# Two pairs of input transfers joined, and the opening order of three engines rewritten, in a gated cross-attention block with a routed low-rank layer

## The chip, the cores and the metric

The kernel runs on the eight cores of one Trainium2 chip. Every core has the same program and its own four of the 32 batches, so no core waits for another. The time is the device time in microseconds of the slowest core. Each core has five instruction streams that run side by side and meet at semaphores: TensorE (PE, matrix products), VectorE (DVE), ScalarE (ACT), GpSimd (POOL) and SyncE (SP, which issues most transfers). An engine takes its instructions strictly in the order in which they are written, so an instruction that waits holds back all that stands behind it on that engine.

## The reference

```python
x = x + tanh(g_xattn) * xattn(layernorm(x), ctx_1024, Wq, Wk, Wv, Wskip)
x = x + tanh(g_ffn) * ffn(layernorm(x), A, B, Wr)

def xattn(up, down, Wq, Wk, Wv, Wskip):          # up: (32, 64, 512), down: (32, 64, 128)
    q, k, v = Wq @ up, Wk @ down, Wv @ down      # per batch, over the 64 channels
    attention = softmax(q.T @ k / 8, axis=-1)    # 512 x 128 per batch
    return Wskip @ up + v @ attention.T

def ffn(x, A, B, Wr):                            # 64 experts of rank 16, 16 chosen per row
    scores = x @ Wr.T
    G = softmax over the 16 largest scores, 0 elsewhere
    return 2 * sum over experts of G * (x A.T) B.T
```

## The kernel before

A core holds its four batches as two tiles of 128 rows by 512 columns, two batches of 64 channels in each; `t` is the tile, 0 or 1, and the names `x`, `xn`, `prob`, `max_made` and so on carry it as an index. The opening, up to about 21 us, is the attention of both tiles; behind it follow the products with the expert matrices A (`hidden`) and B (`project_first`, `project_last`), which occupy PE to the end. There is no scheduler: every engine's instructions stand in an order that is written out by hand, by calls of small functions, and the change is in that order.

The opening in the names of the code. DVE takes the moments of a tile's rows in two halves (`statistics`, L511) and joins them (`mean`, L518), POOL makes the reciprocal deviation (`deviation_x`, L286), and DVE normalizes the tile in two pieces of 128 and 384 columns (`normalize`, L522). Meanwhile PE multiplies the two weight matrices into one 64 x 64 product (L920), ACT copies it (`qk_product`), and PE turns it with the context `ctx[t]` into one matrix per tile (L929), which ACT copies to `g_bd` and `g_last`. The energies of a tile are then the product of `xn[t]` with that matrix: `energies_first` (L748) for tile 0 and `energies_last` (L762) for tile 1. Each tile's energies are handled in four units `u`: DVE takes the row maxima (`largest`, L526), ACT the exponentials of two 128-column parts, each with its sum (`exps`, L363), DVE the reciprocal of the sums (`reciprocals`, L538), and POOL, for one unit ACT (`divide_by_act`, L389) and for the last one DVE, the division. PE turns the quotients, ACT and DVE copy them back, and PE multiplies them with `v`.

Beside this chain stand `value` (L735, the product of context and value weights, copied by ACT in `copy_v`, L377), `make_skip_w` (L370 and L372, ACT), `skip` (L774, the product of `xn[t]` with the skip weights), and `keep_busy` (L914), which issues products of ones whose results are not used.

The weights `Wq` and `Wk` arrive with the context of tile 0 in one transfer to `qkc`; the context of tile 1 has its own, as have the halves of each tile of `x`. SP issues `qkc`, `ctx_last`, the second half of `x[1]` and `vs` (value and skip weights and the two gates), then A, Wr and B. ACT issues both halves of `x[0]` and the first half of `x[1]`.

Of the kernel before, what the change touches and what calls it, by code (L numbers as in the profile page):

```python
# [13 lines left out]
P = 128  # L14
# [10 lines left out]
def build_program(batches, C, N, M, K, RANK):  # L25

    TILES = batches * C // P
# [8 lines left out]
    nc = bass.Bass("TRN2", target_bir_lowering=False)  # L36

    def dram(name, shape, kind="ExternalInput"):
        return nc.dram_tensor(name, shape, F32, kind=kind).ap()

    x_d = dram("x", [TILES, P, N])
    ctx_d = dram("ctx", [P, M])
    qkc_d = dram("qkc", [P, 2 * C + M])
    vs_d = dram("vs", [P, 2 * P + 2])
    wr_d = dram("wr", [P, CHUNKS, K])
    a_d = dram("a", [GROUPS, P, CHUNKS, 2 * P])
# [7 lines left out]
    def sb(name, shape, dt=F32, offset=0):  # L54
        nonlocal used
        gap = (offset - used) % LINE
        if gap:
            stack.enter_context(nc.sbuf_tensor(f"gap_before_{name}", [P, gap // 4], F32))
        size = 4 * int(np.prod(shape[1:]))
        used += gap + -(-size // 32) * 32  # L60
        return stack.enter_context(nc.sbuf_tensor(name, shape, dt))
# [4 lines left out]
    def sem(name):  # L66
        return stack.enter_context(nc.semaphore(name))

    def sems(name, count=TILES):
        return [sem(f"{name}{n}") for n in range(count)]  # L70


    qkc = sb("qkc_sb", [P, 2 * C + M])
    wq, wk = (qkc[:, n * C:(n + 1) * C] for n in range(2))
    ctx_last = sb("ctx_sb", [P, M])
    ctx = [qkc[:, 2 * C:2 * C + M], ctx_last[:]]
    vs = sb("vs_sb", [P, 2 * P + 2])
    wv_bd, ws_bd = (vs[:, n * P:(n + 1) * P] for n in range(2))
    g_both = vs[:, 2 * P:2 * P + 2]
# [15 lines left out]
    x = per_tile("x_sb", [P, N + 1])  # L95
    stats = per_tile("stats", [P, 2, 6])
# [43 lines left out]
    bank = [stack.enter_context(nc.psum_tensor(f"bank{n}", [P, 512], F32)) for n in range(8)]  # L140
# [35 lines left out]


    x0_in = sems("x0_in", 2)
    x1_in = sems("x1_in", 2)
    ctx_in = sem("ctx_in")  # L180
    qk_in = sem("qk_in")
    vs_in = sem("vs_in")
    wr_in = sem("wr_in")
# [44 lines left out]
    ln1_step = sems("ln1_step")  # L228
# [22 lines left out]
    with stack, nc.Block() as block:  # L251

        @block.sync
        def _(sp):
            sp.dma_start(qkc[:], qkc_d).then_inc(qk_in, 16)
            sp.dma_start(ctx_last[:], ctx_d).then_inc(ctx_in, 16)
            sp.dma_start(x[1][:, N // 2:N], x_d[1, :, N // 2:N]).then_inc(x1_in[1], 16)
            sp.dma_start(vs[:], vs_d).then_inc(vs_in, 16)
            for s in range(2):
                chunks = slice(s * HALVES, (s + 1) * HALVES)  # L260
                sp.dma_start(a_raw[:, 0, chunks], a_d[0, :, chunks]).then_inc(a0_in[s], 16)
            sp.dma_start(wr_raw[:], wr_d).then_inc(wr_in, 16)
            for g in range(1, GROUPS):
                sp.dma_start(a_raw[:, g], a_d[g]).then_inc(a_in[g], 16)
            for g in range(GROUPS):
                sp.dma_start(b_raw[:, 2 * g:2 * g + 2], b_d[g]).then_inc(b_in[g], 16)

            for t in range(TILES):
                for n in range(2):
                    cols = slice(n * N // 2, (n + 1) * N // 2)  # L270
                    sp.wait_ge(result_made[t], n + 1)
                    sp.dma_start(out_d[t, :, cols], result[t][:, cols]).then_inc(stored, 16)
            sp.wait_ge(stored, 16 * 2 * TILES)
# [64 lines left out]
        def _(act):  # L338
            act.dma_start(x[0][:, 0:N // 2], x_d[0, :, 0:N // 2]).then_inc(x0_in[0], 16)
            act.dma_start(x[0][:, N // 2:N], x_d[0, :, N // 2:N]).then_inc(x0_in[1], 16)  # L340
            act.dma_start(x[1][:, 0:N // 2], x_d[1, :, 0:N // 2]).then_inc(x1_in[0], 16)
            nc.scalar.activation(table_warm[:], nc.const_aps.tensor(0.0, (P, 1), F32), ACT.Exp)

            def split_a(g):
# [14 lines left out]
            def exps(t, u):  # L359

                act.wait_ge(max_made[t], u + 1)
                for i in range(2):
                    w = nc.scalar.activation(unit(prob[t], t, u)[:, i], ps_e[t][u][:, i * M:(i + 1) * M], ACT.Exp,  # L363
                                             bias=unit(minus_max[t], t, u)[:, i:i + 1], accum_out=ps_e[t][u][:, 2 * M + i:2 * M + i + 1])
                w.then_inc(exp_made[t], 1)
# [8 lines left out]
            def copy_v():  # L374

                act.wait_ge(v_made, 1)
                nc.scalar.activation(v[:].rearrange("p t c -> p (t c)"), ps_v[:, 0:TILES * P], ACT.Copy,  # L377
                                     scale=tanh_g[:, 0:1]).then_inc(v_copied, 1)
# [78 lines left out]
            make_skip_w()  # L457
            exps(0, 1)
            exps(0, 2)
            exps(0, 3)  # L460
            copy_v()
            divide_by_act()
            exps(1, 0)
            exps(1, 1)
# [37 lines left out]
        def _(dve):  # L502
# [1 line left out]
            for n in range(COLUMNS_COPIED):  # L504
                nc.vector.tensor_copy(copied_zero[:, n:n + 1], nc.const_aps.tensor(0.0, (P, 1), F32))

            def statistics(t):

                for s in range(2):
                    dve.wait_ge((x0_in if t == 0 else x1_in)[s], 16)  # L510
                    nc.vector.bn_stats(stats[t][:, s, :], x[t][:, s * N // 2:(s + 1) * N // 2]).then_inc(ln1_step[t], 1)  # L511

            def mean(t):

                dve.wait_ge(ln1_step[t], 1)
                nc.vector.tensor_scalar(stats[t][:, 0, 2:3], stats[t][:, 0, 2:3], EPS * N, None, ALU.add).then_inc(ln1_step[t], 1)
                dve.wait_ge(ln1_step[t], 3)
                nc.vector.bn_aggr(mean_var[t][:], stats[t][:].rearrange("p s f -> p (s f)")).then_inc(ln1_step[t], 1)  # L518

            def normalize(t, cols=slice(0, N)):  # L520
                dve.wait_ge(rstd_made[t], 1)
                nc.vector.tensor_scalar(xn[t][:, cols], x[t][:, cols], mean_var[t][:, 0:1], rstd[t][:], ALU.subtract, ALU.mult).then_inc(xn_made[t], 1)  # L522

            def largest(t, u):
                dve.wait_ge(e_made[t], u + 1 if t == 0 else u // 2 + 1)
                nc.vector.tensor_reduce(unit(minus_max[t], t, u), ps_e[t][u][:, 0:2 * M].rearrange("p (i m) -> p i m", m=M),  # L526
                                        axis=AX_X, op=ALU.max, negate=True).then_inc(max_made[t], 1)
# [8 lines left out]
            def reciprocals(t, u):  # L536
                dve.wait_ge(exp_made[t], u + 1)
                nc.vector.reciprocal(unit(prob_rec[t], t, u), ps_e[t][u][:, 2 * M:2 * M + 2]).then_inc(rec_made[t], 1)  # L538
# [118 lines left out]
                nc.vector.tensor_tensor(result[t][:, cols], ps_out[t][n], signed_x1[t][:, cols],  # L657
                                        ALU.add if x1_sign[t][n] > 0 else ALU.subtract).then_inc(result_made[t], 1)

            statistics(0)  # L660
            mean(0)
            normalize(0, slice(0, P))
            normalize(0, slice(P, N))
            largest(0, 0)
            statistics(1)
            largest(0, 1)
            mean(1)
            largest(0, 2)
            reciprocals(0, 0)
            largest(0, 3)  # L670
            normalize(1, slice(0, P))
            normalize(1, slice(P, N))
            reciprocals(0, 1)
            reciprocals(0, 2)
            reciprocals(0, 3)
            largest(1, 0)
            largest(1, 1)
            largest(1, 2)
            largest(1, 3)
# [45 lines left out]
        def _(pe):  # L725
# [6 lines left out]
            def value(t):  # L732
                if t == 0:
                    pe.wait_ge(vs_in, 16)
                w = nc.tensor.matmul(ps_v[:, t * P:(t + 1) * P], ctx[t], wv_bd, start=True, stop=True)  # L735
                if t == TILES - 1:
                    w.then_inc(v_made, 1)
# [29 lines left out]
            def skip(t, s):  # L767

                pe.wait_ge(skip_w_made, 1)
                if (t, s) == (1, 0):  # L770

                    pe.wait_ge(rec_made[0], 4)
                cols = slice(s * N // 2, (s + 1) * N // 2 + t * s)
                nc.tensor.matmul(ps_y[t][s], skip_w[:], xn[t][:, cols], start=t > 0 or s == 0, stop=False)  # L774
# [136 lines left out]
            def keep_busy(count, unused):  # L911

                for _ in range(count):
                    nc.tensor.matmul(unused[:, 0:P], ones, ones, start=True, stop=True)  # L914
# [7 lines left out]
            keep_busy(8, bank[7])  # L922
            pe.wait_ge(qk_made, 1)
            for t in range(TILES):
                if t == 1:
                    pe.wait_ge(ctx_in, 16)
                for b in range(2):
                    own = slice(b * C, (b + 1) * C)
                    w = nc.tensor.matmul(ps_g[t][own, 0:M], qk_product[own, :], ctx[t][own, :], start=True, stop=True)  # L929
                w.then_inc(g_made[t], 1)  # L930
            keep_busy(14, bank[7])
            for q in range(CHUNKS):
                energies_first(q)
            pe.wait_ge(constants_made, 4)
            value(0)
            value(1)
            keep_busy(6, bank[7])
            skip(0, 0)
            skip(0, 1)
            keep_busy(4, bank[3])  # L940
            energies_last(0)
            energies_last(1)
            energies_last(2)
            energies_last(3)
            skip(1, 1)
# [91 lines left out]
```

## Time and profile before

| what | value |
|---|---|
| three timed runs, median (lowest to highest) | 49.24 us (48.9 to 50.13) |
| profiled execution, its own time | 48.77 us |
| span of the slowest core (core 4) in it | 47.2 us |
| spans of all cores | 46.8 to 47.2 us |
| share of the span: PE, DVE, ACT, POOL | 91%, 62%, 58%, 41% |
| granted TensorE clock, by core | 0.994 to 1.000 |

The span runs from a core's first instruction to its last; the 1.57 us between it and the execution's own time lie around it and are not in the trace. All later times count from the start of the span of the core named, core 4 unless another is named. PE's share is high partly because `keep_busy` fills it and because the ends of its products are modelled, so it does not by itself say that PE is the bound in the opening.

### The profile page before, as it was taken

What the parts mean: (1) busy time and instruction counts of PE and PEld (TensorE: products, weight loads), DVE (VectorE), ACT (ScalarE), POOL (GpSimd) and SP (SyncE); (2) the same over time, 40 slices, a digit from 0 to 9 for tenths busy, and PEclk for the clock granted to TensorE, in tenths of its full rate; (3) what the DMA queues carried; (4) which work ended last, traced back from release to release, by engine and by line L of the source; (5) the groups of instructions that cost most, each with busy time, mean ns of one, the idle gap of its engine ahead of it and who ended that gap; (6) DMA issues with size and microseconds to landing.
All of it is one profiled execution on the core that took longest, in us unless ns stands there. A gap on an engine that the chain in (4) does not pass through costs nothing.

```text
span 47.2 us, 1212 instructions; the slowest of 8 cores (46.8 to 47.2 us)
## 1 busy us (share of the span) xinstructions
PE 43.1 (91%) x339; PEld 37.3 (79%) x339; DVE 29.1 (62%) x105; ACT 27.2 (58%) x78; POOL 19.3 (41%) x30
## 2 busy tenths in 40 slices
PE   0999998999999999899999999999999999999700
PEld 0997886887876555679999999999888779999500
DVE  0803425998699754995879995999998406030120
ACT  0093160599999979789999999699942000000000
POOL 2300040031959497082589999303998000000000
PEclk9999999999999999999999999999999999999999
DMA  0389878999999999720000000000000000412003
GB/s 0 27 252 207 151 173 286 301 308 371 364 288 330 312 330 302 260 121 28 3 0 0 14 0 0 0 0 0 7 0 7 0 14 0 174 49 105 6 4 107
DMA packets 3031, 5.79 MB, mean 123 GB/s; under 512 B 336, under 2 KB 1872, under 8 KB 3024
## 3 DMA queue, kind: packets, MB, share of 16 engines
q1 hardware_dynamic: 2592, 5.31, 36.0%
q10 hardware_dynamic: 432, 0.39, 2.9%
q8 instruction: 3, 0.05, 0.4%
q14 instruction: 4, 0.03, 0.2%
HBM read 5.18 MB, written 0.52 MB: 121 GB/s over the span
## 4 chain that ended last, share of the span: by engine, by line
PE 76%; DMA 8%; DVE 4%; issue 3%; POOL 1%; ACTq 1%; DVEq 0%; POOLq 0%
PE bank L875 8%; DMA x_sb<-x 8%; PE bank L889 8%; PE bank L880 8%; PE bank L729 8%; PE bank L730 8%; PE bank L728 8%; PE bank L774 5%; PE bank L748 4%; PE bank L818 4%; PE bank L788 3%; PE bank L762 2%; PE bank L845 2%; PE bank L827 2%; PE bank L806 2%
## 5 line engine op out<-in xcount | busy, mean ns | idle before, releaser
L914 PE MATMUL bank<-const-bfloat16-1.0 128*128 128x128 bf16 x67 | 6.7, 269 | 1.1 <-PEq L36 1.1
L728 PE MATMUL bank<-b_hi,hgt_hi 128*128 128x256 f32 (+1 forms) x24 | 7.6, 316 | 0.0
L729 PE MATMUL bank<-b_lo,hgt_hi 128*128 128x256 f32 (+1 forms) x24 | 7.6, 316 | 0.0
L730 PE MATMUL bank<-b_hi,hgt_lo 128*128 128x256 f32 (+1 forms) x24 | 7.6, 316 | 0.0
L914 PEld LDWEIGHTS bank<-const-bfloat16-1.0 128*128 128x128 bf16 x67 | 5.7, 123 | 1.5 <-issue 1.2
L363 ACT ACTIVATE prob<-bank,minus_max 128x128 f32<-128x128 f32 x16 | 5.2, 402 | 1.6 <-DVE minus_max L526 1.6
L657 DVE TENSOR_TENSOR result<-bank,signed_x 128x256 f32<-128x256 f32 x4 | 1.6, 423 | 6.4 <-PE bank L730 6.4
L303 POOL TENSOR_TENSOR a_lo<-a_raw,a_hi 128x512 fp32r<-128x512 f32 x4 | 5.1, 1292 | 0.0
L307 POOL TENSOR_TENSOR b_lo<-b_raw,b_hi 128x512 fp32r<-128x512 f32 x3 | 3.8, 1295 | 2.7 <-ACT b_hi L357 2.7
L730 PEld LDWEIGHTS bank<-b_hi,hgt_lo 128*128 128x128 f32 x24 | 4.5, 188 | 0.4
L728 PEld LDWEIGHTS bank<-b_hi,hgt_hi 128*128 128x128 f32 x24 | 4.5, 188 | 0.4
L729 PEld LDWEIGHTS bank<-b_lo,hgt_hi 128*128 128x128 f32 x24 | 4.5, 188 | 0.4
L889 PE MATMUL bank<-xft_hi,a_lo 128*128 128x256 f32 x32 | 4.7, 282 | 0.0
L875 PE MATMUL bank<-xft_hi,a_hi 128*128 128x256 f32 x32 | 4.7, 282 | 0.0
L880 PE MATMUL bank<-xft_lo,a_hi 128*128 128x256 f32 x32 | 4.5, 282 | 0.0
L286 POOL TENSOR_TENSOR rstd<-mean_var,minus_half 128x1 f32<-128x1 f32 x2 | 1.1, 550 | 7.8 <-DVE mean_var L518 7.8
L296 POOL TENSOR_TENSOR prob_n<-prob,prob_rec 128x256 f32<-128x256 f32 x6 | 3.6, 613 | 1.6 <-DVE prob_rec L538 1.5
L875 PEld LDWEIGHTS bank<-xft_hi,a_hi 128*128 128x128 f32 x32 | 4.1, 188 | 0.2 <-issue 0.2
L357 ACT ACTIVATE b_hi<-b_raw 128x1024 fp32r<-128x1024 f32 x4 | 4.2, 1049 | 0.0
L889 PEld LDWEIGHTS bank<-xft_hi,a_lo 128*128 128x128 f32 x32 | 4.1, 188 | 0.0
L880 PEld LDWEIGHTS bank<-xft_lo,a_hi 128*128 128x128 f32 x32 | 4.0, 188 | 0.0
L312 POOL TENSOR_TENSOR a_lo<-a_raw,a_hi 128x512 fp32r<-128x512 f32 x2 | 2.6, 1284 | 2.4 <-DVE xf L569 1.7
(105 smaller groups left out, 85.7 us busy)
## 6 DMA issues: line engine op xcount, KB each, us to landing
b_raw<-b SPq DMA_DIRECT2D x4, 512.0 KB, 13.1
a_raw<-a SPq DMA_DIRECT2D x3, 512.0 KB, 9.8
a_raw<-a SPq DMA_DIRECT2D x2, 256.0 KB, 8.3
out<-result SPq DMA_DIRECT2D x4, 128.0 KB, 1.8
x_sb<-x ACTq DMA_DIRECT2D x3, 128.0 KB, 3.8
vs_sb<-vs SPq DMA_DIRECT2D x1, 129.0 KB, 5.6
qkc_sb<-qkc SPq DMA_DIRECT2D x1, 128.0 KB, 2.9
x_sb<-x SPq DMA_DIRECT2D x1, 128.0 KB, 5.6
```

The lines of the kernel that those rows point to most:

```text
L296: nc.gpsimd.tensor_tensor(unit(prob_n[t], t, u), unit(prob[t], t, u), unit(prob_rec[t], t, u).unsqueeze(2).to_broadcast([P, 2, M]), ALU.mu ...
L303: nc.gpsimd.tensor_tensor(a_lo[:, g, chunks], a_raw[:, g, chunks], a_hi[:, g, chunks].bitcast(F32), ALU.subtract).then_inc(a_lo_made, 1)
L307: nc.gpsimd.tensor_tensor(b_lo[:, j], b_raw[:, j], b_hi[:, j].bitcast(F32), ALU.subtract).then_inc(b_lo_made, 1)
L357: nc.scalar.activation(b_hi[:, own], b_raw[:, own], ACT.Copy).then_inc(b_hi_made, 1)
L363: w = nc.scalar.activation(unit(prob[t], t, u)[:, i], ps_e[t][u][:, i * M:(i + 1) * M], ACT.Exp, bias=unit(minus_max[t], t, u)[:, i:i + 1] ...
L728: nc.tensor.matmul(dst, hi_l, hi_r, start=start, stop=False)
L729: nc.tensor.matmul(dst, hi_l, lo_r, start=False, stop=False)
L730: return nc.tensor.matmul(dst, lo_l, hi_r, start=False, stop=stop)
L875: nc.tensor.matmul(dst, a_hi[:, g, c, own], xft_hi[:, c], start=n == 0 and c == 0, stop=False)
L880: nc.tensor.matmul(dst, a_hi[:, g, c, own], xft_lo[:, c], start=False, stop=False)
L889: w = nc.tensor.matmul(dst, a_lo[:, g, c, own], xft_hi[:, c], start=False, stop=n == 1 and c == CHUNKS - 1)
L914: nc.tensor.matmul(unused[:, 0:P], ones, ones, start=True, stop=True)
```

## The change

The context of tile 1 joins the `qkc` transfer, which grows from 256 to 384 columns (128 to 192 KB), and the two halves of `x[1]` become one transfer of 512 columns (256 KB) that SP issues second. A transfer fewer is issued by SP and one fewer by ACT, and the product with the second context no longer has a wait of its own.

SP's first transfers, before:

```order
L255 DMA qkc_sb<-qkc 128x256
L256 DMA ctx_sb<-ctx 128x128
L257 DMA x_sb1<-x 128x256
L258 DMA vs_sb<-vs 128x258
L261 DMA a_raw<-a 128x512 x2
```

SP's first transfers with the change:

```order
L252 DMA qkc_sb<-qkc 128x384
L253 DMA x_sb1<-x 128x512
L254 DMA vs_sb<-vs 128x258
L257 DMA a_raw<-a 128x512 x2
L258 DMA wr_raw<-wr 128x256
```

The second row is gone, its bytes are in the first, and all that stood behind it is issued one place earlier.

On DVE, from the normalizing of tile 0 to the first maxima of tile 1, before (the digit behind a name is the tile, behind `bank` the PSUM bank):

```order
L522 TENSOR_SCALAR xn0<-x_sb0,mean_var0,rstd0 128x384
L526 TENSOR_REDUCE minus_max0<-bank0 128x2
L511 BN_STATS stats1<-x_sb1 128x6 x2
L526 TENSOR_REDUCE minus_max0<-bank1 128x2
L516 TENSOR_SCALAR stats1<-stats1 128x1
L518 BN_AGGR mean_var1<-stats1 128x2
L526 TENSOR_REDUCE minus_max0<-bank2 128x2
L538 RECIPROCAL prob_rec0<-bank0 128x2
L526 TENSOR_REDUCE minus_max0<-bank6 128x2
L522 TENSOR_SCALAR xn1<-x_sb1,mean_var1,rstd1 128x128
L522 TENSOR_SCALAR xn1<-x_sb1,mean_var1,rstd1 128x384
```

The same stretch of DVE with the change:

```order
L519 TENSOR_SCALAR xn0<-x_sb0,mean_var0,rstd0 128x384
L508 BN_STATS stats1<-x_sb1 128x6 x2
L523 TENSOR_REDUCE minus_max0<-bank0 128x2
L513 TENSOR_SCALAR stats1<-stats1 128x1
L515 BN_AGGR mean_var1<-stats1 128x2
L523 TENSOR_REDUCE minus_max0<-bank1 128x2
L523 TENSOR_REDUCE minus_max0<-bank2 128x2
L519 TENSOR_SCALAR xn1<-x_sb1,mean_var1,rstd1 128x128
L519 TENSOR_SCALAR xn1<-x_sb1,mean_var1,rstd1 128x384
L523 TENSOR_REDUCE minus_max0<-bank6 128x2
L535 RECIPROCAL prob_rec0<-bank0 128x2
```

The two statistics of tile 1 now stand ahead of tile 0's first maximum, its joined moments ahead of the second, and its normalizing ahead of the fourth maximum and the first reciprocal. One reciprocal of tile 0 also moves behind the first maximum of tile 1.

On PE, from tile 0's last energies to tile 1's last ones, before:

```order
L748 MATMUL bank6<-g_bd,xn0 128x256
L735 MATMUL bank5<-vs_sb,qkc_sb 128x128
L735 MATMUL bank5<-vs_sb,ctx_sb 128x128
L914 MATMUL bank7<-const-bfloat16-1.0 128x128 x6
L774 MATMUL bank7<-xn0,skip_w 128x256 x2
L914 MATMUL bank3<-const-bfloat16-1.0 128x128 x4
L762 MATMUL bank3<-g_last,xn1 128x128
L762 MATMUL bank4<-g_last,xn1 128x128
```

The same stretch of PE with the change:

```order
L747 MATMUL bank6<-g_bd,xn0 128x256
L913 MATMUL bank3<-const-bfloat16-1.0 128x128 x10
L734 MATMUL bank5<-vs_sb,qkc_sb 128x128 x2
L773 MATMUL bank7<-xn0,skip_w 128x256
L761 MATMUL bank3<-g_last,xn1 128x128
L761 MATMUL bank4<-g_last,xn1 128x128
L761 MATMUL bank3<-g_last,xn1 128x128
L761 MATMUL bank4<-g_last,xn1 128x128
L773 MATMUL bank7<-xn0,skip_w 128x256
```

The ten products of ones stand together ahead of the values, and tile 0's second skip product has moved from ahead of tile 1's energies into their middle. On ACT one instruction moves: `copy_v` goes from behind tile 0's fourth exponentials to ahead of them.

```diff
-    qkc = sb("qkc_sb", [P, 2 * C + M])
+    qkc = sb("qkc_sb", [P, 2 * C + 2 * M])
-    ctx_last = sb("ctx_sb", [P, M])
-    ctx = [qkc[:, 2 * C:2 * C + M], ctx_last[:]]
+    ctx = [qkc[:, 2 * C + t * M:2 * C + (t + 1) * M] for t in range(TILES)]
...
             sp.dma_start(qkc[:], qkc_d).then_inc(qk_in, 16)
-            sp.dma_start(ctx_last[:], ctx_d).then_inc(ctx_in, 16)
-            sp.dma_start(x[1][:, N // 2:N], x_d[1, :, N // 2:N]).then_inc(x1_in[1], 16)
+            sp.dma_start(x[1][:, 0:N], x_d[1]).then_inc(x1_in, 16)
...
-            act.dma_start(x[1][:, 0:N // 2], x_d[1, :, 0:N // 2]).then_inc(x1_in[0], 16)
...
             exps(0, 2)
+            copy_v()
             exps(0, 3)
-            copy_v()
...
             for t in range(TILES):
-                if t == 1:
-                    pe.wait_ge(ctx_in, 16)
                 for b in range(2):
...
             pe.wait_ge(constants_made, 4)
+            keep_busy(10, bank[3])
             value(0)
             value(1)
-            keep_busy(6, bank[7])
             skip(0, 0)
-            skip(0, 1)
-            keep_busy(4, bank[3])
             energies_last(0)
             energies_last(1)
+            skip(0, 1)
             energies_last(2)
```

## Rows read from the trace of the kernel before

**Rows 1.** The chain that ended last, core 4: start us, us, what

```profile
1.50 3.80 DMA x_sb<-x
...
7.48 1.97 PE bank L748 x8
```

**Rows 2.** ACT in order of time, core 4: start us, us, what, [idle before]

```profile
8.78 0.37 ACT L363 ACTIVATE prob<-bank,minus_max 128x128 f32<-128x128 f32 x1 [1.61 <-DVE minus_max L526]
...
11.82 0.56 ACT L377 ACTIVATE v<-bank,tanh_g 128x256 f32<-128x256 f32 x1
12.17 0.79 ACT L389 ACTIVATE prob_n<-prob,prob_rec 128x128 f32<-128x128 f32 x2
12.87 0.37 ACT L363 ACTIVATE prob<-bank,minus_max 128x128 f32<-128x128 f32 x1
...
15.29 0.76 ACT L352 ACTIVATE a_hi<-a_raw 128x512 fp32r<-128x512 f32 x1
```

**Rows 3.** DVE in order of time, core 4

```profile
6.99 0.73 DVE L522 TENSOR_SCALAR xn<-x_sb,mean_var,rstd 128x128 f32<-128x128 f32 x2 [0.81 <-POOL rstd L286]
8.26 0.42 DVE L526 TENSOR_REDUCE minus_max<-bank 128x2 f32<-128x256 f32 x1 [0.53 <-PE bank L748]
8.60 0.74 DVE L511 BATCH_NORM_STATS2 stats<-x_sb 128x6 f32<-128x256 f32 x2
9.26 0.41 DVE L526 TENSOR_REDUCE minus_max<-bank 128x2 f32<-128x256 f32 x1
...
9.83 0.21 DVE L518 BATCH_NORM_AGGREGATE mean_var<-stats 128x2 f32<-128x12 f32 x1
...
10.85 0.73 DVE L522 TENSOR_SCALAR xn<-x_sb,mean_var,rstd 128x128 f32<-128x128 f32 x2
...
12.35 1.42 DVE L526 TENSOR_REDUCE minus_max<-bank 128x2 f32<-128x256 f32 x4
```

**Rows 4.** PE in order of time, core 4

```profile
4.17 0.48 PE L920 MATMUL bank<-qkc_sb 64*64 64x64 f32 x4
...
4.58 1.04 PE L914 MATMUL bank<-const-bfloat16-1.0 128*128 128x128 bf16 x8
...
6.35 0.99 PE L914 MATMUL bank<-const-bfloat16-1.0 128*128 128x128 bf16 x14
...
10.26 1.10 PE L774 MATMUL bank<-xn,skip_w 128*128 128x256 f32 x4
...
11.52 1.16 PE L762 MATMUL bank<-g_last,xn 64*128 64x128 f32 x16
```

**Rows 5.** Issues on SP and ACT in order of time, core 4

```profile
1.06 0.38 SPq L255 DMA_DIRECT2D qkc_sb<-qkc  x1
...
1.49 0.42 SPq L256 DMA_DIRECT2D ctx_sb<-ctx  x1
...
1.96 0.43 SPq L257 DMA_DIRECT2D x_sb<-x  x1
1.99 0.45 ACTq L341 DMA_DIRECT2D x_sb<-x  x1
```

**Rows 6.** Transfers by line, core 4: count, KB each, median us from issue to landing

```profile
qkc_sb<-qkc SPq DMA_DIRECT2D x1, 128.0 KB, 2.9
x_sb<-x SPq DMA_DIRECT2D x1, 128.0 KB, 5.6
...
ctx_sb<-ctx SPq DMA_DIRECT2D x1, 64.0 KB, 3.6
```

**Rows 7.** The tile x_sb on core 4: its four transfers

```profile
DMA to landing us min/median/max: 3.1/4.7/5.7
```

**Rows 8.** The eight fillers of Rows 4 on core 5

```profile
4.74 0.64 PE L914 MATMUL bank<-const-bfloat16-1.0 128*128 128x128 bf16 x8
```

**Rows 9.** The list of cores: span, mean granted TensorE clock

```profile
core 6: 46.8 us, clock 1.000
```

**Rows 10.** DVE in order of time, core 6: the first maximum

```profile
7.88 0.42 DVE L526 TENSOR_REDUCE minus_max<-bank 128x2 f32<-128x256 f32 x1 [0.53 <-PE bank L748]
```

More of the change, by code:

```diff
@@ L41, in build_program @@
     x_d = dram("x", [TILES, P, N])
-    ctx_d = dram("ctx", [P, M])
-    qkc_d = dram("qkc", [P, 2 * C + M])
+    qkc_d = dram("qkc", [P, 2 * C + 2 * M])
     vs_d = dram("vs", [P, 2 * P + 2])
@@ L178, in build_program @@
     x0_in = sems("x0_in", 2)
-    x1_in = sems("x1_in", 2)
-    ctx_in = sem("ctx_in")
+    x1_in = sem("x1_in")
     qk_in = sem("qk_in")
@@ L505, in _, with statistics @@
                 nc.vector.tensor_copy(copied_zero[:, n:n + 1], nc.const_aps.tensor(0.0, (P, 1), F32))
[L507 to L511, printed above, removed]
+            def statistics(t, s):
+                if t == 0:
+                    dve.wait_ge(x0_in[s], 16)
+                elif s == 0:
+                    dve.wait_ge(x1_in, 16)
+                nc.vector.bn_stats(stats[t][:, s, :], x[t][:, s * N // 2:(s + 1) * N // 2]).then_inc(ln1_step[t], 1)
             def mean(t):
@@ L658, in finish @@
                                         ALU.add if x1_sign[t][n] > 0 else ALU.subtract).then_inc(result_made[t], 1)
-            statistics(0)
+            statistics(0, 0)
+            statistics(0, 1)
             mean(0)
@@ L663, in _ @@
             normalize(0, slice(P, N))
+            statistics(1, 0)
+            statistics(1, 1)
             largest(0, 0)
-            statistics(1)
+            mean(1)
             largest(0, 1)
-            mean(1)
             largest(0, 2)
-            reciprocals(0, 0)
-            largest(0, 3)
             normalize(1, slice(0, P))
             normalize(1, slice(P, N))
+            largest(0, 3)
+            reciprocals(0, 0)
             reciprocals(0, 1)
             reciprocals(0, 2)
+            largest(1, 0)
             reciprocals(0, 3)
-            largest(1, 0)
             largest(1, 1)
@@ L1029 @@
             "x": np.ascontiguousarray(x[own].reshape(tiles, P, N)),
-            "ctx": np.ascontiguousarray(ctx[own].reshape(tiles, P, M)[1]),
-            "qkc": np.ascontiguousarray(np.concatenate([qk, ctx[own].reshape(tiles, P, M)[0]], axis=1)),
+            "qkc": np.ascontiguousarray(np.concatenate([qk, *ctx[own].reshape(tiles, P, M)], axis=1)),
             "vs": vs, "wr": wr, "a": a, "b": b,
```

## The prediction

> **What bounds the kernel now.** I read four views of the opening, the part that the change touches. The chain of waits comes first. It runs from the landing of tile 0's second half at 1.50 + 3.80 = 5.30 us through statistics and normalizing to the first energies at 7.48 [rows 1], and from there on it names PE alone to the end. The reader should distrust that middle: an engine that is filled with products of ones looks busy, and the chain follows it.
>
> The second view is ACT in order of time. Its first exponentials start at 8.78, after 1.61 us of waiting for the first row maximum; from there down to 15.29 no row of ACT has an idle time in brackets, so it worked through 6.51 us [rows 2]. The exponentials of tile 1 begin at 12.87, which is 0.09 before the two divisions of 12.17 + 0.79 = 12.96 end: they begin when ACT is free. Everything behind them (the last reciprocal, the last division, turning, attention, the second tile's sums, and then the products with A and B) is paced by these exponentials.
>
> The third view is DVE: it idles 0.53 us before the first maximum at 8.26, and what ends that wait is PE's first energies [rows 3]. The fourth is PE, where tile 1's energies stand at 11.52, behind both skips of tile 0 (1.10 us from 10.26) and four fillers [rows 4]. So PE and DVE do hold tile 1's energies back; ACT could not have used them sooner. The bound of the opening is **ACT's unbroken run, and its start is set by the first maximum.** That the end follows this start one for one shows across cores: core 6 has its first maximum at 7.88 and a span of 46.8 [rows 9, 10], core 4 has 8.26 [rows 3] and 47.2, 0.38 and 0.4 us apart.
>
> **Tile 1's energies come earlier.** On DVE the joined moments of tile 1 end their wait for other work: they start at 9.83 and its normalizing at 10.85 [rows 3], 1.02 later, with POOL's reciprocal deviation in between. With the change they stand directly behind the first maximum, 0.34 after its start (8.60 - 8.26), and the step of 0.25 before the join, so near 8.9, and the normalized tile can begin near 9.9 instead of 10.85. On PE one skip of half of 1.10 us is still ahead of the energies, and the skip weights are not made earlier, so the energies start near 10.26 + 0.55 = 10.8 instead of 11.52, and the first maximum of tile 1 near 11.6 instead of 12.35. Up to 0.7 us earlier, then. On ACT, however, exactly the same instructions stand between the first exponentials and tile 1's: four pairs of exponentials, the gate and skip weights, the copy of v and two divisions, 12.87 - 8.78 = 4.09 us [rows 2]. The copy of v only changes place with the fourth pair; it needs the values, which with six fillers were through PE by 10.26 and with four more, at 0.13 each at most (1.04 for eight), are by 10.8 [rows 4], while ACT, one pair of some 0.6 earlier, takes the copy at about 11.2. The fourth pair then starts at 11.2 + (12.17 - 11.82) = 11.6, and its maximum, put behind the normalizing, is done near 9.9 + 0.73 + 0.41 = 11.0. **Gain: 0**, and what is late next is ACT itself. If ACT's cover were gone, the edit would be worth the 0.7.
>
> **Tile 1's statistics ahead of the first maximum.** They take 9.26 - 8.60 = 0.66 us of DVE. The normalizing that they now follow ends at 6.99 + 0.73 = 7.72, and the next instruction can start some 0.08 before that (the statistics start at 8.60 behind a maximum that ends at 8.68). So 7.64 + 0.66 = 8.30 instead of 8.26: the idle 0.53 us hides them but for **0.04** [rows 3]. That cover holds only if x[1] has landed by 7.6. Before, its SP half was issued at 1.96 and took 5.6, landing at 7.56; its ACT half, issued at 1.99, is the slowest of the four and took 5.7, landing at 7.69 [rows 5 to 7]. The joined transfer is issued at about 1.49, so as slow as the slowest it lands at 7.2. The bounds: landed in time, nothing; landed at 7.69 as now, with 0.21 from landing to start (3.96 to 4.17, PE's below) and 0.66, the first maximum is at 8.56, a loss of 0.30. I take nothing. Behind that wait DVE's whole opening now queues, the first maximum too.
>
> **The joined weights and context.** This is the step that can cost. The first real product on PE needs only the weights, which land at 1.06 + 2.9 = 3.96; PE starts it at 4.17. The context, issued 0.43 later, took 3.6 [rows 4 to 6]. Joined, weights and context land together. No row shows a transfer of 192 KB at that place. Its bounds are 2.9 and 3.6 us after the issue at 1.06, if the added bytes cost nothing or as much as they do behind the weights now: a delay of 0 to 0.7. An earlier landing than 2.9 is excluded, since the same bytes and more are moved. I take 0.4, nearer the middle than either end, as one row is of fewer bytes and the other of the last bytes of the same 192 KB.
>
> How much of it reaches the maximum is read on PE. Behind the first product stand eight fillers, the two G products and fourteen fillers, in one row of work that ends at 6.35 + 0.99 = 7.34; the energies start at 7.48, when normalized x is there [rows 1, 4]. The slack is 0.14. So 0.4 late gives 0.26, with 0 and 0.56 as the ends. The G product of tile 1 no longer waits by itself, but it stood behind tile 0's and did not idle; nothing is won there.
>
> The Trainium skill's page "DMA: Bandwidth & Descriptors" ("Anatomy of one DMA") has a fixed part per transfer and then bytes at 436 GB/s; worked out from it, an estimate, 64 KB more are 0.15 us, and by that the sum would be about 0 in place of 0.26. Whether the trace agrees is open, since the smaller context took longer from issue to landing than the weights did.
>
> **The issue slots.** SP's later transfers (values, A, Wr, B) are issued one place, 0.43 to 0.47, earlier. Their first user on ACT starts A at 15.29 without a wait [rows 2], so that is worth nothing; ACT's freed slot is worth nothing either, as ACT waits for the first maximum much later. Should the values be late instead, PE's ten fillers stand ahead of them, not behind.
>
> **The sum.** The first maximum waits for the latest of DVE (8.30) and PE (8.26 + 0.26 = 8.52); 8.52 it is, 0.26 later, and ACT's run and the end with it. On the profiled execution that is 48.77 + 0.26 = 49.03. That execution is 0.47 below the median of the three runs, 49.24, so on the median's footing it is **49.5 us**. The bounds of the costs are 0 and 0.56, 49.2 to 49.8. About 2%, 1 us, is what a measurement of this kernel can tell from no change.
>
> **The rivals.** (1) *The earlier energies pay.* If ACT's run has slack that its rows do not show, the 0.7 us come through: 48.5. For it speaks that the chain of waits names PE and not ACT between 7.48 and 15 us; against it the missing idle time on ACT. Chance 0.12.
>
> (2) *The opening slips into the lower clock, slower.* The place is the eight and fourteen fillers ahead of the energies. On core 4 the eight took 1.04 us, on core 5 0.64 [rows 4, 8], though the granted clock reads 1.00 on both; the 0.4 more looks like TensorE's lower level (1.2 GHz) holding longer after its start. If late weights leave PE idle for 0.7 and the lower level is then still held through the fourteen, these grow from 0.99 by some 0.7 (0.05 each, as 0.40 over eight), and the energies start 0.56 + 0.7 = 1.26 late: 50.5. It decides, against a time within 2%, once the start is about 1 us late on one core, since the slowest sets the time. Against it: from 6.35 on core 4's fillers take 0.07 each (0.99 for fourteen), where they took 0.13 (1.04 for eight). Chance 0.12.
>
> (3) *The joined transfers speed up the opening.* The Trainium skill's page "DMA: Bandwidth & Descriptors" ("Rules for kernel authors") tells to coalesce many small transfers into one. As a mechanism here: with two transfers fewer in the first 2 us, tile 0's second half lands sooner and the slowest core's first maximum falls to core 6's, 7.88 in place of 8.26 [rows 3, 10], or 48.9. Against it: the bytes ahead of x[0] on the shared engines do not change. Chance 0.08.
>
> (4) *The edit is neutral*: the joined transfer lands within the slack and the statistics hide, which is the low end of the forecast, and is counted in it.
>
> **How the numbers follow.** The forecast has 0.68, the rivals 0.12, 0.12 and 0.08. The likeliest case gives 49.5, alone within 49.2 to 49.8. The range leaves out 2 in 10: down to 48.6 it takes in rival 3 and nearly rival 1, up to 50.4 nearly rival 2. Faster by over 2% (below 48.26) needs rival 1 and a favourable landing together, 0.04; slower by over 2% (above 50.22) is rival 2 with what a late x[1] may add, 0.12; within 2% is the rest, 0.84.
>
> **What would show it.** Right: tile 1's energies on PE start before 11 while the first exponentials on ACT start between 8.8 and 9.3; ACT has no idle row from there to its first A conversion, still about 6.5 us later; the first real product on PE starts between 4.2 and 4.9. Wrong: tile 1's exponentials start less than 4.09 us after tile 0's, or ACT waits for a maximum in between, or the first maximum is held by x[1]'s landing; and a first maximum earlier than 8.26 on the slowest core would void the sum from its first term.

## The result: slower by 8%, and the profile after

The change measured 53.05 us (52.73 to 53.91, six runs) against 49.69 us (48.9 to 50.88) for the kernel before on the same chips: a ratio of **1.079, 95% interval 1.071 to 1.088**. The forecast was 49.5 us, with a range to 50.4. The profiled execution took 52.94 us, the one before 48.77. Ratios here and below count only runs in the faster of the two states into which the executions of every kernel here fall; of the experiments below e6, e7 and e9 have one such run each (49.30, 51.50 and 49.16 us, beside 49.1 for the kernel before), so they have no ratio, and of the profiles of these three and of e4 and e5, which show slow runs, only the opening is read.

The list of cores comes first: the change has spread them over 3.5 us, where they lay within 0.4.

```profile
core 2: 51.4 us, clock 1.000
...
core 6: 47.9 us, clock 1.000
core 7: 51.1 us, clock 0.967
```

DVE in order of time on core 2, now the slowest, against [rows 3]:

```profile
4.83 0.43 DVE L508 BATCH_NORM_STATS2 stats<-x_sb 128x6 f32<-128x256 f32 x1 [2.63 <-DMA x_sb<-x]
7.57 0.43 DVE L508 BATCH_NORM_STATS2 stats<-x_sb 128x6 f32<-128x256 f32 x1 [2.32 <-DMA x_sb<-x]
...
9.17 0.73 DVE L519 TENSOR_SCALAR xn<-x_sb,mean_var,rstd 128x128 f32<-128x128 f32 x2 [0.80 <-POOL rstd L282]
...
10.96 0.42 DVE L523 TENSOR_REDUCE minus_max<-bank 128x2 f32<-128x256 f32 x1 [0.40 <-PE bank L747]
```

The second statistics belong to **tile 0**, whose transfers the change did not touch. They wait 2.32 us for x. Before, core 4 began to normalize at 6.99 [rows 3], 1.60 after these statistics, which puts them at 5.39; now they start at 7.57, 2.18 later, and normalizing follows 1.60 behind them again.

Core 4, the slowest before, shows this delay by itself, since its energies still take 1.97 us. Its second statistics start at 7.79 instead of 5.39, its first maximum at 10.70 instead of 8.26, and its span is 49.5 instead of 47.2:

```profile
7.79 0.43 DVE L508 BATCH_NORM_STATS2 stats<-x_sb 128x6 f32<-128x256 f32 x1 [2.03 <-DMA x_sb<-x]
...
10.70 0.41 DVE L523 TENSOR_REDUCE minus_max<-bank 128x2 f32<-128x256 f32 x1
```

Where the bytes went shows in the DMA view cut off at 4 us: queue, packets, MB, share of 16 engines; q1 is SP's queue, q10 ACT's. First core 4 of the kernel before, then core 2 of the change.

```profile
q1 hardware_dynamic: 288, 0.20, 25.4%
q10 hardware_dynamic: 234, 0.22, 15.5%
```

```profile
q1 hardware_dynamic: 185, 0.28, 27.7%
q10 hardware_dynamic: 142, 0.13, 9.4%
```

Both moved the same total, 0.42 and 0.41 MB, and in both SP's queue was somewhat ahead in packets (1.23 and 1.30 to ACT's one). What changed is the size of SP's packets: rows of 1.5 and 2 KB beside ACT's rows of 1 KB. Of tile 0's 0.26 MB only half was in by 4 us. The same view from 3 to 6 us shows the sharing with both queues at work, again core 4 of the kernel before, then core 2 of the change:

```profile
q1 hardware_dynamic: 386, 0.29, 51.7%
q10 hardware_dynamic: 356, 0.32, 38.3%
```

```profile
q1 hardware_dynamic: 253, 0.40, 55.5%
q10 hardware_dynamic: 230, 0.21, 35.2%
```

The total is 0.61 MB in both and the packets stand at 1.08 and 1.10 to one, while ACT's share of the bytes falls from 0.32 to 0.21 MB; even shares of the bytes would have left it 0.30. **The two queues take turns by packets, so the queue with the longer rows takes the bytes.** The Trainium skill's page "DMA: Bandwidth & Descriptors" ("Queues, rings and completion order") says that an engine goes round its queues at packet boundaries; the nearly even counts agree, where a packet of this view is about one row (142 for 0.13 MB). Its rule to coalesce many small transfers ("Rules for kernel authors"), rival 3's, went the other way here: the joined transfers took the bandwidth from the one transfer that everything waits for.

PE on core 2, against [rows 4]:

```profile
4.69 0.48 PE L919 MATMUL bank<-qkc_sb 64*64 64x64 f32 x4 [0.45 <-DMA qkc_sb<-qkc]
...
7.12 1.67 PE L913 MATMUL bank<-const-bfloat16-1.0 128*128 128x128 bf16 x14
...
9.66 3.75 PE L747 MATMUL bank<-g_bd,xn 128*128 128x256 f32 x8 [0.86 <-DVE xn L519]
```

The fourteen fillers took 1.67 us instead of 0.99, and tile 0's energies 3.75 instead of 1.97 [rows 1, 4]. Cores 1 and 7 have 3.19 and 3.26, the other five 1.97. The fillers tell two cases apart. On core 2 they were slow already, behind a first product that waited for the weights until 4.69; on cores 1 and 7 they took 0.99, and only the energies behind the wait for x are slow. Core 1:

```profile
6.94 0.99 PE L913 MATMUL bank<-const-bfloat16-1.0 128*128 128x128 bf16 x14
9.70 3.19 PE L747 MATMUL bank<-g_bd,xn 128*128 128x256 f32 x8 [1.77 <-DVE xn L519]
```

There the granted clock shows it, in the table of stretches (us, PE, PEld, DVE, ACT and POOL busy, granted clock, DMA share, GB/s):

```profile
9.00:10.00 1.00, 0.30 (x2) 0.30 (x2) 0.79 (x3) 0.00 (x0) 0.10 (x1) 1.00 0.93 294
10.00:11.00 1.00, 1.00 (x5) 0.77 (x4) 0.99 (x4) 0.00 (x0) 0.00 (x0) 0.64 1.03 377
11.00:12.00 1.00, 1.00 (x4) 0.82 (x3) 0.62 (x2) 0.88 (x6) 0.55 (x1) 0.50 1.09 369
...
14.00:15.00 1.00, 1.00 (x10) 0.67 (x10) 0.00 (x0) 0.51 (x2) 0.94 (x2) 1.00 0.94 332
```

0.50 is the lower of the two levels, 1.2 GHz; PE had idled 1.77 us ahead of these energies, until its wait for normalized x ended. On core 2 the column reads 1.00 throughout; that its clock was low too is argued from the durations (0.12 us a filler against 0.07), not shown.

Slow energies starve ACT. Its rows with a wait on core 2, and the end of its run, against [rows 2]:

```profile
11.48 0.37 ACT L358 ACTIVATE prob<-bank,minus_max 128x128 f32<-128x128 f32 x1 [3.76 <-DVE minus_max L523]
...
14.85 0.47 ACT L372 ACTIVATE v<-bank,tanh_g 128x256 f32<-128x256 f32 x1 [0.77 <-PE bank L734]
...
16.88 0.37 ACT L358 ACTIVATE prob<-bank,minus_max 128x128 f32<-128x128 f32 x1 [0.34 <-DVE minus_max L523]
...
19.30 0.76 ACT L347 ACTIVATE a_hi<-a_raw 128x512 fp32r<-128x512 f32 x1
```

On core 6, where PE kept its clock, the run has no wait:

```profile
9.53 0.37 ACT L358 ACTIVATE prob<-bank,minus_max 128x128 f32<-128x128 f32 x1 [2.86 <-DVE minus_max L523]
...
15.91 0.87 ACT L347 ACTIVATE a_hi<-a_raw 128x512 fp32r<-128x512 f32 x1
```

**The sum on the slowest core.** The first maximum is at 10.96 instead of 8.26, 2.70 later: 2.18 from tile 0's second half, and the other 0.52 between normalizing and maximum (1.79 against 1.27), from the slow energies. ACT's run takes 7.82 instead of 6.51, 1.31 more. Together 4.01 of the 4.2 us by which the span grew (51.4 against 47.2).

### The profile page after: what moved, and what is told of

It is laid out like the page before. It is cut to its first block, busy times and chain, and to the rows that moved or that the text cites. A ratio compares the mean times of both kernels' runs of the same rounds, so it can differ in the third digit from the quotient of the medians.

```text
span 51.4 us, 1208 instructions; the slowest of 8 cores (47.9 to 51.4 us)
## 1 busy us (share of the span) xinstructions
PE 46.2 (90%) x339; PEld 39.4 (77%) x339; DVE 29.0 (56%) x105; ACT 27.5 (54%) x78; POOL 19.3 (37%) x30
## 4 chain that ended last, share of the span: by engine, by line
PE 74%; DMA 12%; DVE 4%; issue 3%; POOL 1%; ACTq 1%; DVEq 0%; POOLq 0%
DMA x_sb<-x 12%; PE bank L874 8%; PE bank L888 7%; PE bank L879 7%; PE bank L747 7%; PE bank L729 7%; PE bank L727 7%; PE bank L728 7%; PE bank L773 4%; PE bank L817 4%; PE bank L787 3%; PE bank L761 3%; PE bank L844 2%; PE bank L826 2%; PE bank L913 2%
## 5 line engine op out<-in xcount | busy, mean ns | idle before, releaser
L913 PE MATMUL bank<-const-bfloat16-1.0 128*128 128x128 bf16 x67 | 7.5, 296 | 1.1 <-PEq L36 1.1
L913 PEld LDWEIGHTS bank<-const-bfloat16-1.0 128*128 128x128 bf16 x67 | 6.6, 139 | 1.9 <-issue 1.7
L299 POOL TENSOR_TENSOR a_lo<-a_raw,a_hi 128x512 fp32r<-128x512 f32 x4 | 5.1, 1291 | 0.0
L523 DVE TENSOR_REDUCE minus_max<-bank 128x2 f32<-128x256 f32 x8 | 3.3, 420 | 2.9 <-PE bank L761 2.0
L747 PE MATMUL bank<-g_bd,xn 128*128 128x256 f32 x8 | 3.8, 651 | 0.9 <-DVE xn L519 0.9
L508 DVE BATCH_NORM_STATS2 stats<-x_sb 128x6 f32<-128x256 f32 x4 | 1.6, 420 | 4.9 <-DMA x_sb<-x 4.9
```

The lines of the kernel that those rows point to most:

```text
L299: nc.gpsimd.tensor_tensor(a_lo[:, g, chunks], a_raw[:, g, chunks], a_hi[:, g, chunks].bitcast(F32), ALU.subtract).then_inc(a_lo_made, 1)
L747: nc.tensor.matmul(ps_e[0][q][:, 0:2 * M], xn[0][:, q * P:(q + 1) * P], g_bd[:].rearrange("p b m -> p (b m)"), start=True, stop=True).then ...
```

## The experiments

The theory after the result: (a) SP's longer rows hold tile 0's second half back, and (b) PE's wait for it costs the clock. The rivals: the new orders cost the time; the joined weights do; a joined x[1] does, wherever it stands. Below, "second half" is the start of tile 0's second statistics, as median (and span) over the eight cores; where one row holds both statistics, its start is taken. The kernel before has 5.1 (4.8 to 5.4), the change 7.2 (6.1 to 7.8).

**e1, e2, e11: orders or transfers.** e1 is the change with the four transfers of before, e2 the orders of before with the joined transfers, and e11 is e1 with one more edit:

```diff
+            largest(0, 0)
             statistics(1, 0)
             statistics(1, 1)
-            largest(0, 0)
```

> The four input transfers as before, with the new orders on DVE, ACT and PE. Theory (the joined x[1], issued beside x[0]'s second half, holds that half back, and PE's longer wait for it then costs its clock): x[0]'s second half starts its statistics at 4.7 to 5.4 us on all cores again, tile 0's energies take under 2.0 us, and the time is that of before, ratio 0.99 to 1.01. Rival (the orders themselves cost, since statistics of tile 1 stand ahead of the first maximum and the fillers ahead of the values): ratio 1.04 or more, with the energies of tile 0 starting near 7.5 and ACT idle in its run of exponentials.

> The two joined transfers with the orders of before. Theory (transfers): x[0]'s second half starts its statistics at 6 to 7.8 us, as with the whole change, and the ratio is 1.06 to 1.09. Rival (orders): the ratio is 0.99 to 1.02, and x[0]'s lateness is made up elsewhere.

> The new orders with the transfers of before (as in the first experiment), but the two statistics of tile 1 back behind the first maximum. Theory (in the first experiment the first maximum stood 0.4 to 1.0 us later than PE's energies needed, since the statistics ahead of it waited for x[1]): the first maximum starts 0.8 us after tile 0's energies on every core and the ratio falls from 1.02 to 0.99 to 1.01. Rival (the 1.02 came from PE's late start alone): the maximum is no earlier against the energies, ratio 1.01 to 1.03.

Measured: e1 1.022 (1.004 to 1.039), second half 5.1 (4.4 to 5.7); e2 **1.070** (1.059 to 1.081), second half 7.4 (5.8 to 8.0); e11 1.005 (1.002 to 1.008), second half 5.5. So the transfers carry the loss. The orders gain nothing by themselves. e1's small loss has two parts. In its profile three cores (0, 2, 4) have energies of 2.4 to 2.7 us behind weights that landed late, and others have a first maximum that waits for x[1] through the statistics ahead of it. On core 3, DVE and then PE:

```profile
7.89 0.75 DVE L513 BATCH_NORM_STATS2 stats<-x_sb 128x6 f32<-128x256 f32 x2 [1.13 <-DMA x_sb<-x]
8.56 0.41 DVE L528 TENSOR_REDUCE minus_max<-bank 128x2 f32<-128x256 f32 x1
```

```profile
6.81 1.94 PE L752 MATMUL bank<-g_bd,xn 128*128 128x256 f32 x8
```

The maximum stands 1.75 behind the start of the energies, where before it was 0.78 (8.26 - 7.48 in [rows 1, 3]): 0.97 lost. In e11 the distance is about 0.78 on every core. How e1's 2% divides between the two parts is not settled: the three cores with slow energies are the slowest of that profile (48.9 to 49.0), and e11's profile, in which PE's first product starts by 4.49 on every core, has no such core.

**e3, e5, e6: where x[1] stands, and in what rows.** e3 gives the joined x[1] to ACT behind x[0]; e5 leaves it on SP as the third transfer, with the contexts in two transfers as before; e6 has it on SP in two halves of 1 KB rows.

```diff
# e3
-            sp.dma_start(x[1][:, 0:N], x_d[1]).then_inc(x1_in, 16)
+            act.dma_start(x[1][:, 0:N], x_d[1]).then_inc(x1_in, 16)
# e5
+            sp.dma_start(ctx_last[:], ctx_d).then_inc(ctx_in, 16)
             sp.dma_start(x[1][:, 0:N], x_d[1]).then_inc(x1_in, 16)
...
# e6
-            sp.dma_start(x[1][:, 0:N], x_d[1]).then_inc(x1_in, 16)
+            for s in range(2):
+                cols = slice(s * N // 2, (s + 1) * N // 2)
+                sp.dma_start(x[1][:, cols], x_d[1, :, cols]).then_inc(x1_in[s], 16)
...
```

> The whole change, but ACT issues the joined x[1] as its third transfer, behind both halves of x[0], and SP no longer issues it. Theory (it is x[1]'s place in time, beside x[0]'s second half, that holds that half back): the second half's statistics start at 4.7 to 5.5 us and the first maximum at 8.0 to 8.6 on all cores, ratio 0.99 to 1.02. Rival (that x[1] is one transfer of 2 KB rows, wherever it is issued): x[0]'s second half or x[1] itself lands 1 us or more late, ratio 1.04 or more. Second rival (the joined weights and context cost it): PE's first product starts at 4.5 to 5.2 and the energies follow it late, ratio 1.02 to 1.04 with x[0] in time.

> The new orders; weights and context of tile 0, and the context of tile 1, in two transfers as before; the joined x[1] on SP as its third. Theory of rows (the transfers of SP and ACT are served row by row in turn, 128 rows each, so what counts for x[0] is how many KB SP's first 256 rows hold: 192 KB before, 448 KB with the change, 192 KB here): x[0]'s second half starts its statistics at 4.4 to 5.7 us. Theory of the joined transfer (256 KB of x[1] in one piece near the start crowd x[0] out whatever stands ahead of them): 6.0 us or later. Either way the first maximum also waits for x[1]'s landing, so the ratio is 1.02 to 1.05 by the first and 1.06 or more by the second.

> The whole change, but x[1] comes in two halves of 1 KB rows, one behind the other, both from SP. Theory of rows: SP's first 256 rows hold 192 + 128 = 320 KB, between before (192) and the change (448), so x[0]'s second half starts its statistics about half as late: 5.0 to 6.5 us, ratio 1.03 to 1.05. Theory of the joined transfer's bytes: the same 448 KB stand beside x[0] as in the whole change, and the statistics start at 6.1 to 7.8 us again, ratio 1.07 to 1.08.

Measured: e3 1.080 (1.061 to 1.099), second half 6.5 (5.9 to 6.9), and x[1] so late that the first maximum waits for it, at 10.1 to 12.2. My theory of the time, x[1] issued too early, fell here: with x[1] out of the way SP's queue brings the joined weights, the values and A in its place, and ACT's queue is as badly off. The transfers of x on ACT, by size and us to landing, on core 2:

```profile
x_sb<-x ACTq DMA_DIRECT2D x2, 128.0 KB, 4.4
x_sb<-x ACTq DMA_DIRECT2D x1, 256.0 KB, 7.4
```

That is what the turns by rows were then proposed for, and e5 and e6 tested them. e5: **1.004** (0.998 to 1.010), second half 5.4 (one core 6.8). The joined x[1] does no harm once 256 shorter rows stand ahead of it. The ratio of 1.02 to 1.05 that I expected was a miss: x[1] held the first maximum back by 0.5 and 0.3 us, and on two cores only. e6: second half 5.8 (4.7 to 6.9), between the two, as the 320 KB of SP's first 256 rows lie between 192 and 448. The DMA view cut off at 4 us, e5 on core 0, then e6 on core 1:

```profile
q1 hardware_dynamic: 271, 0.21, 27.2%
q10 hardware_dynamic: 248, 0.23, 16.3%
```

```profile
q1 hardware_dynamic: 229, 0.28, 27.6%
q10 hardware_dynamic: 167, 0.15, 11.1%
```

**e7, e10: longer rows for tile 0 itself.** e7 is the change, e10 the kernel before, each with x[0] in one transfer:

```diff
-            act.dma_start(x[0][:, 0:N // 2], x_d[0, :, 0:N // 2]).then_inc(x0_in[0], 16)
-            act.dma_start(x[0][:, N // 2:N], x_d[0, :, N // 2:N]).then_inc(x0_in[1], 16)
+            act.dma_start(x[0][:, 0:N], x_d[0]).then_inc(x0_in, 16)
...
```

> The whole change, with tile 0 of x as one transfer of 2 KB rows too. Theory of rows: x[0] needs only 128 turns then, in which SP moves its 192 KB of weights and contexts and nothing of x[1]; its statistics start at 4.6 to 5.7 us, and the ratio is 1.00 to 1.04, the rest being PE's start and x[1]'s landing. Theory of the joined transfer's bytes: x[0] is as late as with the change, 6 us or later, ratio 1.06 or more.

> The kernel before, with tile 0 of x as one transfer of 2 KB rows and nothing else changed. Theory of rows: x[0] comes sooner, at the weights' cost: its statistics start at 4.2 to 5.0 us where they ended at 4.8 to 5.4, and the weights land up to 0.5 us later, PE's first product starting at 4.2 to 4.9; ratio 0.99 to 1.02. Theory without turns by rows (bytes in order of issue): x[0] lands where its second half did, 4.8 to 5.4, and the weights as before; ratio 1.00.

Measured, for both halves together: e7 4.5 to 5.7 on seven cores and 7.0 on one; e10 1.034 (1.028 to 1.040), worse than expected, with 4.1 to 5.7 (median 4.9, hardly earlier than the 5.1 of the kernel before). In e7 SP's transfers are those of the change, and x[0]'s rows have grown. The same view at 4 us on e7's core 1 shows all of x[0] in, in 143 packets:

```profile
q1 hardware_dynamic: 178, 0.27, 25.8%
q10 hardware_dynamic: 143, 0.26, 19.8%
```

This is what turns by packets foretell, but it does not test them alone: the second half is also issued 0.44 us earlier than in the change, ahead of x[1]. The packet counts from 3 to 6 us remain the more direct evidence. e7 and e10 also show the price: now the weights or the contexts are late (weights 3.1 to 5.6 us after issue in e7, 2.8 to 4.0 in the change), PE starts late, and on three cores each the fourteen fillers take 1.67 or 1.68 us and tile 0's energies 2.0 to 3.2.

**e4, e12: the clock by itself.** e4 is the change with more fillers ahead of tile 0's energies, e12 the kernel before with none:

```diff
# e4
-            keep_busy(14, bank[7])
+            keep_busy(30, bank[7])
# e12
-            keep_busy(14, bank[7])
```

> The whole change, with 30 in place of 14 products of ones ahead of tile 0's energies, so that PE idles less while x[0]'s second half is late. Theory (on the cores where tile 0's energies take 3.2 to 3.75 us, PE had idled ahead of them and was back at the lower clock): the energies take 2.0 us on all cores, ACT's run from first exponentials to A's first conversion falls from 7.9 to about 6.5 us on those cores, and the time falls by 1 to 1.4 us against the whole change, ratio to the kernel before 1.05 to 1.06. Rival (those energies are slow for another reason, such as the late transfers): they stay at 3.2 us or more and the ratio at 1.08.

> The kernel before without the 14 products of ones ahead of tile 0's energies; the transfers are untouched. Theory (a PE that idles ahead of the energies is back at, or still at, the lower clock when they come): PE idles 0.8 to 1.8 us ahead of them, they start at 7.1 to 7.5 as before, but on three or more cores they take 2.4 to 3.8 us in place of 1.97, ACT's run grows by up to 1.4 us there, and the ratio is 1.02 to 1.04. Rival (the slow energies of the change came from the transfers' lateness alone): they take under 2.0 us, ratio 0.99 to 1.01.

Measured: e4 1.063 (1.039 to 1.086), with tile 0 as late as in the change (7.0) and energies of 1.97 us on seven cores, 3.10 on one. Energies on core 2, grouped by line (count, busy us, mean ns, idle before), the change and then e4:

```profile
L747 PE MATMUL bank<-g_bd,xn 128*128 128x256 f32 x8 | 3.8, 651 | 0.9 <-DVE xn L519 0.9
```

```profile
L747 PE MATMUL bank<-g_bd,xn 128*128 128x256 f32 x8 | 2.0, 388 | 1.9 <-DVE xn L519 1.9
```

e12: 1.023 (1.017 to 1.030) with the transfers untouched. Its profile has one core, not three, with slow energies, and the others have them as before; core 6, then core 0:

```profile
7.16 3.55 PE L748 MATMUL bank<-g_bd,xn 128*128 128x256 f32 x8 [0.49 <-ACT g_bd L452]
```

```profile
6.90 1.97 PE L748 MATMUL bank<-g_bd,xn 128*128 128x256 f32 x8 [1.10 <-DVE xn L522]
```

So a lost clock ahead of tile 0's energies costs 2% by itself, since one core of eight is enough. How much of the change's loss it makes is not settled by e4's time, whose interval overlaps that of the change. Nor is the wait right ahead of the energies the cause on every core: with the thirty fillers core 2 waited longer (1.9 us against 0.9) and was quick, its fillers having run at 0.06 us each behind a first product at 4.29. Core 0 of e12 idled longer than core 6 and was not slowed: the idle time in one row does not foretell which core loses its clock.

**e8, e9: a version to beat both.** e8 is the kernel before with the query and key weights alone in the first transfer and both contexts in the second; e9 adds x[0] in one transfer.

```diff
-    qkc = sb("qkc_sb", [P, 2 * C + M])
+    qkc = sb("qkc_sb", [P, 2 * C])
-    ctx_last = sb("ctx_sb", [P, M])
+    ctx_both = sb("ctx_sb", [P, TILES * M])
...
```

> The kernel before with another cut of the same early bytes: the query and key weights alone in the first transfer (64 KB), both contexts in the second (128 KB); x and all orders as before. Theory of rows: the weights land 0.2 to 0.5 us earlier, PE's first product starts at 4.2 us on all cores, tile 0's energies take under 2.0 us, x[0] is as before, and the time is at or a little below that of before, ratio 0.98 to 1.00. Rival (the weights' landing has nothing to do with what else is in their transfer): PE's first product starts at 4.2 to 5.0 as before, ratio 0.99 to 1.01.

> A version meant to beat both: the orders of before and x[1] in its two transfers, but the query and key weights alone in the first transfer (64 KB), both contexts in the second (128 KB), and tile 0 of x in one transfer of 2 KB rows. Theory of rows: by 4 us both queues have moved some 0.42 MB in every run so far, and weights and x[0] are 0.32 MB, so both are in before the slow stretch from 4 to 6 us; x[0]'s statistics start at 4.2 to 4.9 us on most cores, the first maximum at 7.4 to 8.1, ratio 0.98 to 1.00. Rival (what lands in the slow stretch then is the contexts, and PE waits for them instead): the G products start at 5.8 us or later on some cores, the energies with them, ratio 1.00 to 1.03.

Measured: e8 1.028 (1.021 to 1.034). The weights did come sooner (PE's first product at 4.0 to 4.2 on all cores), but tile 0's second half came at 5.8, and the slowest core of the profile, core 2 at 48.9, waited for the contexts: its products with them start at 6.15, its fillers take 1.68 and its energies 2.71. The first 256 rows of SP hold the same bytes as before, so counting these alone is too simple; what stands beside the second half, now contexts of 1 KB rows in place of 512 B, may be what counts, which was not tried. In e9 x[0] was in earliest of all, 3.9 to 4.8, and the rival I had set against it came true. PE on its core 0:

```profile
6.57 1.12 PE L931 MATMUL bank<-ctx_sb,qk_product 64*64 64x128 f32 x8 [0.67 <-DMA ctx_sb<-ctx]
7.62 1.67 PE L916 MATMUL bank<-const-bfloat16-1.0 128*128 128x128 bf16 x14
```

No version is shown to beat the kernel before. In the cuts tried, some transfer was always late, and each cut only chose which.

## Why the prediction was wrong

*The step that failed* is the one that the sum never had: tile 0's own transfer. I took its landing at 5.30 as given, and dismissed rival 3 with "the bytes ahead of x[0] on the shared engines do not change". They did, from SP's side: 0.28 MB instead of 0.20 by 4 us. The first maximum waited neither for the joined weights' 0.26 us nor for the statistics' 0.04 but for this landing, 2.18 us later on core 2 and 2.40 on core 4, where it made nearly the whole 2.3 us by which the span grew; the working traced what the changed transfers feed, and not what they share the engines with. The sizes to do it stood in the diff: SP's first 256 rows went from 192 to 448 KB.

*Rival 2 had the right mechanism, and on the slowest core part of its cause.* On core 2 the weights were late and the fourteen fillers grew by 0.68 us, where 0.7 was priced. They were through by 8.79, before normalized x was there at 9.66, so their delay was covered; what cost time was that the energies stayed slow, 1.83 us (0.52 + 1.31) against the 1.26 priced. On cores 1 and 7 the fillers kept their pace and the clock was lost in the wait for x, which the rival did not have. Three cores met it, not one, and the chance of 0.12 was too low, in part because the lateness of x was not seen.

*Joined weights.* Their time to landing is 3.20 on average over the cores against 2.94, 0.26 more, where I took 0.4 out of 0 to 0.7. The figures of the Trainium skill, "DMA: Bandwidth & Descriptors", "Anatomy of one DMA", which the page gives for transfers issued by GpSimd and not by SP, made an estimate of 0.15; the trace has more. The bound of 0.7 was misread: the context had landed at 1.49 + 3.6 = 5.09, which is 4.0 behind the first issue and not 3.6, and on core 4 the joined transfer took 4.0. PE's first product stands at 4.17 to 5.20, predicted 4.2 to 4.9. The start itself cost nothing visible, x being later still; on core 2 the slow fillers came behind it.

*Tile 1's energies earlier, gain 0:* right to about 0.1 us. On core 6 they start 2.59 behind the first maximum (11.62 - 9.03), before 3.26 (11.52 - 8.26): 0.67 earlier, as priced. ACT's run there is 6.38 against 6.51, and e11 has no gain.

*Statistics ahead of the first maximum:* hidden in the change, because tile 0 was late. With tile 0 in time they cost 0.40 to 1.02 on the four cores of e1 in which PE was early, where I took nothing out of 0 to 0.30. The bound failed since it was read on the slowest core alone; a core whose energies start early has the longest wait for x[1].

*ACT as the bound of the opening* held where PE kept its clock and broke on cores 1, 2 and 7, where PE paced it.

## What to carry to other kernels

Before joining two transfers, list what moves beside them on the other queue, and compare the row lengths: here the longer rows won the bytes, and the transfer that the first chain waits for should not be the one with the short rows. Reordering work in front of an engine that is busy without a gap bought nothing here. Where eight cores each need a landing and a clock in time, judge the opening on all of them, since the slowest sets the time.

## What was not expected of the hardware

On nearly every core of every run (107 of 112) the transfers slow down after the first rush: fewer MB per us from 4 to 6 us than from 3 to 4. On core 2 of the change the two queues moved 0.41 MB by 4 us, 0.35 of it in the last one, and only 0.26 MB in the next two. A transfer that is not in by 4 us can so land much later. What causes this stretch is open, and how much of tile 0's 2.18 us is due to it was not measured. The granted clock can read 1.00 (core 2) while the same products take 3.75 us instead of 1.97, so it has to be read beside the durations.
